# Full-array matmuls of two cross-attentions issued as two column halves, and the query projection moved up in the pass

## What was changed

`keys`, `values`, `spread_sums`, `add_up`, `spread_peaks`, `project_last` and `project` issue each matmul twice, for output partitions 0 to 63 and 64 to 127, with the matching 64 columns of the stationary operand. `queries` keeps its full-array matmul, moves from between the pieces K 5 and K 6 to ahead of `turn_peaks`, and waits until the last scores have been taken from its bank; ScalarE copies the queries out between V 6 and V 7. `turn_peaks` stays on the full array.

```diff
--- before.py
+++ after.py
@@ -247,6 +247,8 @@
         ACT_TURNS = tuple(kp for kp in range(NP) if kp not in DVE_TURNS)
         TURN_BANK = 4
 
+        HALVES = (slice(0, HD), slice(HD, P))
+
         def row(p):
 
             return p // PAIRS - START // PAIRS
@@ -362,8 +364,9 @@
                     if g % 2 == 0:
                         pe.wait_ge(context_in[g // 2], 16 * (batches_before + row(p)) + 16)
                     for i in range(DC):
-                        last = pe.matmul(c.ps[:, bank, :], W[:, 1, i, :], CT[:, i, g * KG:(g + 1) * KG],
-                                         start=(i == 0), stop=(i == DC - 1))
+                        for half in HALVES:
+                            last = pe.matmul(c.ps[half, bank, :], W[:, 1, i, half], CT[:, i, g * KG:(g + 1) * KG],
+                                             start=(i == 0), stop=(i == DC - 1))
                     last.then_inc(piece_done, 1)
 
                 def values(p, g):
@@ -371,9 +374,11 @@
                         pe.wait_ge(*loaded(p, wv_in))
                     for n in range(KG // P):
                         for i in range(DC):
-                            last = pe.matmul(c.ps[:, PIECE, n * P:(n + 1) * P],
-                                             CT[:, i, g * KG + n * P:g * KG + (n + 1) * P], W[:, 2, i, :],
-                                             start=(i == 0), stop=(i == DC - 1))
+                            at = g * KG + n * P
+                            for half in HALVES:
+                                last = pe.matmul(c.ps[half, PIECE, n * P:(n + 1) * P],
+                                                 CT[:, i, at + half.start:at + half.stop], W[:, 2, i, :],
+                                                 start=(i == 0), stop=(i == DC - 1))
                     last.then_inc(piece_done, 1)
 
                 def piece(m, which):
@@ -388,6 +393,8 @@
 
                 def queries(p):
                     pe.wait_ge(*loaded(p, wq_in))
+                    if not (isinstance(p, int) and p == START):
+                        pe.wait_ge(scores_kept, NP * p)
                     for i in range(DC):
                         last = pe.matmul(c.ps[:, QUERIES, 0:S], W[:, 0, i, :], c.XNT[:, i, bass.ds(row(p) * S, S)],
                                          start=(i == 0), stop=(i == DC - 1))
@@ -434,20 +441,24 @@
                     pe.wait_ge(summed, NP * m + (NP if scoring else LAST_SUMS))
                     if scoring:
                         pe.wait_ge(scores_kept, NP * (m + 1) + NP - 1)
-                    last = pe.matmul(c.ps[:, SUMS_SPREAD, :], c.ones[:, :], FOLD[:, :, :].rearrange("p a n -> p (a n)"),
-                                     start=scoring, stop=scoring)
+                    for half in HALVES:
+                        last = pe.matmul(c.ps[half, SUMS_SPREAD, :], c.ones[:, half],
+                                         FOLD[:, :, :].rearrange("p a n -> p (a n)"), start=scoring, stop=scoring)
                     if not scoring:
                         pe.wait_ge(late_summed, NP - LATE_SUMS - 1)
                         for n in range(2):
-                            last = pe.matmul(c.ps[:, SUMS_SPREAD, :], c.ones[:, :],
-                                             LATE[:, n, :, :].rearrange("p a j -> p (a j)"), start=False, stop=(n == 1))
+                            for half in HALVES:
+                                last = pe.matmul(c.ps[half, SUMS_SPREAD, :], c.ones[:, half],
+                                                 LATE[:, n, :, :].rearrange("p a j -> p (a j)"), start=False,
+                                                 stop=(n == 1))
                     last.then_inc(sums_spread, 1)
 
                 def add_up(m, kp):
                     pe.wait_ge(exp_done, NP * m + kp + 1)
                     for n in range(2):
-                        pe.matmul(c.ps[:, SUMS_SPREAD, :], c.ones[:, :], E[:, kp, :, n, :],
-                                  start=(kp == LAST_SUMS and n == 0), stop=False)
+                        for half in HALVES:
+                            pe.matmul(c.ps[half, SUMS_SPREAD, :], c.ones[:, half], E[:, kp, :, n, :],
+                                      start=(kp == LAST_SUMS and n == 0), stop=False)
 
                 def turn_peaks(p):
                     pe.wait_ge(peaked, 2 * NP * p + 2 * NP)
@@ -457,8 +468,10 @@
 
                 def spread_peaks(p):
                     pe.wait_ge(peaks_placed, p + 1)
-                    pe.matmul(c.ps[:, LOWER, :], c.ones[:, :], DIAG[:, :, :].rearrange("p a n -> p (a n)"),
-                              start=True, stop=True).then_inc(peaks_spread, 1)
+                    for half in HALVES:
+                        last = pe.matmul(c.ps[half, LOWER, :], c.ones[:, half],
+                                         DIAG[:, :, :].rearrange("p a n -> p (a n)"), start=True, stop=True)
+                    last.then_inc(peaks_spread, 1)
 
                 def project_last(m):
                     pe.wait_ge(w_out_in, 16 * m + 16)
@@ -468,9 +481,11 @@
                         else:
                             pe.wait_ge(o_kept, m + 1)
                         for qt in range(2):
-                            last = pe.matmul(c.ps[:, PROJECTED, qt * D:(qt + 1) * D],
-                                             OT[:, h * S + qt * P:h * S + (qt + 1) * P], WO[:, h, :],
-                                             start=(h == 0 and qt == 0), stop=(h == 1), skip_group_check=True)
+                            at = h * S + qt * P
+                            for half in HALVES:
+                                last = pe.matmul(c.ps[half, PROJECTED, qt * D:(qt + 1) * D],
+                                                 OT[:, at + half.start:at + half.stop], WO[:, h, :],
+                                                 start=(h == 0 and qt == 0), stop=(h == 1), skip_group_check=True)
                     last.then_inc(projected, 1)
 
                 def project(m):
@@ -478,9 +493,11 @@
                     pe.wait_ge(o_kept, m + 1)
                     for qt in range(2):
                         for h in range(2):
-                            last = pe.matmul(c.ps[:, PROJECTED, qt * D:(qt + 1) * D],
-                                             OT[:, h * S + qt * P:h * S + (qt + 1) * P], WO[:, h, :],
-                                             start=(h == 0), stop=(h == 1))
+                            at = h * S + qt * P
+                            for half in HALVES:
+                                last = pe.matmul(c.ps[half, PROJECTED, qt * D:(qt + 1) * D],
+                                                 OT[:, at + half.start:at + half.stop], WO[:, h, :],
+                                                 start=(h == 0), stop=(h == 1))
                     last.then_inc(projected, 1)
 
                 def sweep(m, attending, scoring, more_keys):
@@ -501,12 +518,13 @@
                         spread_sums(m, scoring)
                     if scoring:
                         piece(m, ("V", 6))
+                        if more_keys:
+                            queries(m + 2)
                         turn_peaks(m + 1)
                         piece(m, ("V", 7))
                         spread_peaks(m + 1)
                     if more_keys:
                         piece(m, ("K", 5))
-                        queries(m + 2)
                         piece(m, ("K", 6))
                     if attending and scoring:
                         project(m)
@@ -616,10 +634,10 @@
                             exponential(m, 2 * g + AHEAD + 1)
                     if scoring:
                         piece_out(m, ("V", 6))
+                        if more_keys:
+                            queries_out(m + 2)
                         piece_out(m, ("V", 7))
                         piece_out(m, ("K", 5))
-                        if more_keys:
-                            queries_out(m + 2)
                         piece_out(m, ("K", 6))
                         exponential(m + 1, 0)
                         exponential(m + 1, 1)
```

## The computation

```python
# layer 0: 8 heads of 64, no bias ("plain" in the rows)
q = (x @ Wq).reshape(B, N, 8, 64)
k = (context @ Wk).reshape(B, M, 8, 64)
v = (context @ Wv).reshape(B, M, 8, 64)
sim = einsum('bihd,bjhd->bhij', q, k) * 64 ** (-0.5)
out = einsum('bhij,bjhd->bihd', softmax(sim), v).reshape(B, N, 512)
x = x + out @ Wo + bo
# layer 1: 16 heads of 64, with a bias ("biased" in the rows)
scores = einsum('bhqd,bhkd->bhqk', q, k) * 256 ** (-0.5) + attn_bias
out = einsum('bhqk,bhkd->bhqd', softmax(scores), v)
x = x + out @ Wp.T
```

## Where the time went without the edit

| | plain, 180 to 240 us | biased, 1220 to 1340 us | whole span |
|---|---|---|---|
| profiled execution | | | 2074.77 us (span 2073.0) |
| PE busy | 59.75 of 60 us | 119.15 of 120 us | 1918.4 us (93%) |
| PEld busy (weight loads) | 40.26 us | 78.55 us | 1323.0 us (64%) |
| DVE busy | 41.53 us | 112.16 us | 1642.0 us (79%) |
| ACT busy | 35.86 us | 44.82 us | 837.0 us (40%) |
| POOL busy | 33.52 us | 63.52 us | 921.1 us (44%) |
| granted TensorE clock | 1.00 | 1.00 | 0.951 |

### Profiler output for the unedited kernel

How to read it: one execution, slowest core, us unless ns; L and a number is a source line. 1 busy time by engine, 2 the same in 40 slices (tenths; PEclk the granted TensorE clock), 3 DMA queues, 4 the chain that set the end, 5 groups by cost and what they waited for, 6 DMA issues and landing times. The chain is left out here.

```text
span 2073.0 us, 34534 instructions
## 1 busy us (share of the span) xinstructions
PE 1918.4 (93%) x12576; PEld 1323.0 (64%) x12578; DVE 1642.0 (79%) x2124; ACT 837.0 (40%) x1119; POOL 921.1 (44%) x434
## 2 busy tenths in 40 slices
PE   7999999999877969899999999999999999998737
PEld 4666666667447858866666666666666666666425
DVE  4566767667877446688999999999999999999873
ACT  3656655566431124414333343334333343333401
POOL 0346555475450024207554655547555565547300
PEclk9999999999978769999999999999999999999957
DMA  3000210000030033100000000020000000000000
GB/s 129 9 13 0 73 33 13 0 13 9 6 133 1 2 125 87 46 3 7 13 13 13 0 13 13 15 78 13 13 13 13 0 13 13 13 1 8 29 18 10
DMA packets 27734, 52.46 MB, mean 25 GB/s; under 512 B 4243, under 2 KB 15268, under 8 KB 27172
## 3 DMA queue, kind: packets, MB, share of 16 engines
q1 hardware_dynamic: 27216, 51.60, 7.5%
q10 hardware_dynamic: 468, 0.16, 0.0%
HBM read 51.23 MB, written 0.52 MB: 25 GB/s over the span
## 5 line engine op out<-in xcount | busy, mean ns | idle before, releaser
L343 POOL TENSOR_TENSOR biased_sums<-biased_sums,biased_scores 128x1024 f32<-128x1024 f32 x216 | 510.8, 2365 | 182.0 <-ACT biased_scores L603 165.5
L664 DVE TENSOR_TENSOR biased_scores<-ps,bias 128x1024 f32<-128x1024 f32 x256 | 311.3, 1216 | 52.2 <-PE ps L414 45.1
L678 DVE TENSOR_TENSOR ps<-ps,biased_scores 128x512 f32<-128x512 f32 x480 | 332.0, 692 | 4.1
L685 DVE TENSOR_TENSOR biased_scores<-biased_scores,ps 128x1024 f32<-128x1024 f32 x256 | 305.0, 1211 | 1.2 <-PE ps L460 1.2
L343 POOL TENSOR_TENSOR plain_sums<-plain_sums,plain_scores 128x1024 f32<-128x1024 f32 x104 | 245.8, 2363 | 80.6 <-ACT plain_scores L603 71.5
L374 PEld LDWEIGHTS ps<-weights_again,context_again 128*128 128x128 f32 x2048 | 238.9, 192 | 48.0 <-issue 34.0
L374 PE MATMUL ps<-weights_again,context_again 128*128 128x128 f32 x2048 | 261.3, 281 | 2.7 <-ACT biased_values L587 1.4
L414 PE MATMUL ps<-biased_queries,keys_again 64*128 64x256 f32 x2048 | 258.3, 391 | 5.8 <-DVE biased_scores L664 5.1
L603 ACT ACTIVATE biased_scores<-biased_scores 128x1024 f32<-128x1024 f32 x256 | 256.6, 1049 | 14.8 <-DVE biased_scores L685 13.8
L678 DVE TENSOR_TENSOR ps<-ps,plain_scores 128x512 f32<-128x512 f32 x240 | 167.3, 697 | 110.6 <-ACT plain_scores L598 105.7
L426 PE MATMUL ps<-biased_scores,biased_values 128*64 128x256 f32 x2048 | 250.5, 387 | 0.8 <-ACT biased_scores L603 0.4
(11 more groups left out here) (392 smaller groups left out, 2368.3 us busy)
## 6 DMA issues: line engine op xcount, KB each, us to landing
context<-in_ctx_t SPq DMA_DIRECT2D x8, 1024.0 KB, 5.2
context_again<-in_ctx_t SPq DMA_DIRECT2D x8, 1024.0 KB, 7.0
moe_w<-in_moe_w SPq DMA_DIRECT2D x32, 256.0 KB, 2.7
weights_again<-in_wqkv SPq DMA_DIRECT2D x45, 128.0 KB, 2.1
bias<-in_fside SPq DMA_DIRECT2D x1, 4096.0 KB, 15.9
biased_w_out<-in_w_out SPq DMA_DIRECT2D x16, 256.0 KB, 2.6
weights<-in_wqkv SPq DMA_DIRECT2D x21, 128.0 KB, 2.2
plain_w_out<-in_w_out SPq DMA_DIRECT2D x8, 256.0 KB, 2.6
```

The costliest lines, as they stand in the source:

```text
L343: pool.tensor_tensor(both(SUM[:, :, :, :]), both((E[:, 0] if kp == 1 else SUM)[:, :, :, :]), both(E[:, kp, :, :, :]), ALU.add).then_inc(su ...
L664: dve.tensor_tensor(E[:, kp, :, :, :].rearrange("p (h t) n j -> p h t (n j)", h=2), scores_bank(kp).rearrange("p (h t n) -> p h t n", h=2, ...
L678: ins = dve.tensor_tensor(to, highest, E[:, kp, :, n, :], ALU.max)
L685: dve.tensor_tensor(at, at, c.ps[:, LOWER, :].rearrange("p (a j) -> p a j", a=HQ).unsqueeze(2) .to_broadcast([P, HQ, 2, P]), ALU.add).then ...
```

## Measured

Change in run time: -1.6%.

The kernel after the change takes 2043.63 us (median of 4 runs, 2040.57 to 2048.80) against 2077.03 us before on the same chip: a ratio of 0.9835, 95% interval 0.9813 to 0.9856, so about 33 us less. The prediction had the side right and the size wrong (2066 us forecast). The profiled execution took 2046.66 us, with a span of 2044.9 us.

The account below looks back on a forecast made before the run. TensorE was taken to bound both cross-attentions. Saving 0.9 us a pass on switches, less the added wait, left 0.3 us in 8 plain and 0.6 us in 16 biased passes: about 12 us, so 2066 us, range 2040 to 2092.

Parts of the forecast that it names:

- the side: Whole kernel: faster by over 0.3% at chance 0.58, within 0.3% at 0.17, slower by over 0.3% at 0.25.
- about 0.1 us for a switch: Between pieces and weighing on TensorE: 11 division changes go, two come; nine times 0.1 saves 0.9 us a pass.
- a piece in halves should stream as long as a full one: Keys and values pieces on TensorE: issuing them in column halves was claimed to leave their streaming time unchanged.
- The wait that the change adds: K 5 to K 6, uncovered: 0.85 us for ScalarE; 0.6 us back per plain pass, 0.3 us lost per biased.
- some 6% of room on VectorE: Biased cross-attention: VectorE, busy 112.16 of 120 us, has only some 6% of room behind TensorE.
- The way to the other side: Halved values pieces held by instructions or loads: 38 us over 24 passes, so 2104 us; slower by over 0.3%: chance 0.25.

## Looking back

### Why the side was right and the size wrong

**The main cause: TensorE no longer changes its division between weighing and the pieces around it.** Weighing runs in column halves, the pieces of keys and values ran on the full array. A pass went from a piece to weighing eight times and from weighing to a piece three times; with the pieces in halves too, these eleven changes of the array's division (switches) are gone. With only the eleven pieces that stand among weighing and scores in halves, and everything else as before, the kernel took 2041.70 us against 2075.51, as fast as the full change (ratios 0.9842 and 0.9835). With only the five pieces at the end of the pass in halves, where that adds nine switches and removes one, it took 2093.43 us: slower by 0.9%. So halves pay through their neighbours. A smaller part of the gain is the halved piece itself, which is 0.05 to 0.08 us shorter where it follows scores.

**The step that failed: "about 0.1 us for a switch. Nine times 0.1 is 0.9 us a pass", beside "a piece in halves should stream as long as a full one".** The prediction took the price of a switch from one pair of rows, the length of a values piece ahead of weighing and ahead of another full-array group (1.98 and 1.88 us). That sees one side of the switch, and the halved piece's own gain was put at nothing. The distances between the starts of the groups, before and after, give all of it in a pass:

| from, to | times | before | after |
|---|---|---|---|
| values, weighing | 3 | 1.98 us | 1.80 us |
| keys, weighing | 4 | 1.91 us | 1.77 us |
| keys (after the projection), weighing | 1 | 1.81 us | 1.72 us |
| weighing, values | 3 | 1.88 us | 1.73 us |
| values (after weighing), scores | 3 | 1.98 us | 1.85 us |
| weighing (after a piece), scores | 5 | 1.88 us | 1.83 us |
| keys, sums | 1 | 1.82 us | 1.77 us |

Together that is 0.54 + 0.56 + 0.09 + 0.45 + 0.39 + 0.25 + 0.05 = 2.33 us a pass. Without the rounding it is 2.40 us: from the projection to the next sums the plain pass went from 55.35 to 52.95 us.

Two things are mixed in these rows: the keys piece of the last row loses no switch (scores in front and sums behind as before), and it fell all the same. In the first pass, which has no weighing, a piece stands between two groups of scores. The scores use row halves, so both sides keep a switch whether the piece is halved or not. Values and keys there, first before, then after:

```profile
33.34 2.05 PE L374 MATMUL ps<-weights,context 128*128 128x128 f32 x16
35.32 2.00 PE L414 MATMUL ps<-plain_queries,plain_keys 64*128 64x256 f32 x16
...
60.96 1.99 PE L365 MATMUL ps<-context,weights 128*128 128x512 f32 x4
62.88 2.00 PE L414 MATMUL ps<-plain_queries,plain_keys 64*128 64x256 f32 x16
```

```profile
32.74 1.97 PE L379 MATMUL ps<-weights,context 128*64 128x128 f32 x32
34.63 2.00 PE L421 MATMUL ps<-plain_queries,plain_keys 64*128 64x256 f32 x16
...
59.80 1.94 PE L368 MATMUL ps<-context,weights 128*64 128x512 f32 x8
61.66 2.00 PE L421 MATMUL ps<-plain_queries,plain_keys 64*128 64x256 f32 x16
```

The values piece went from 1.98 to 1.89 us and the keys piece from 1.92 to 1.86 us with no switch removed. Together with the steady passes of all traces, this separates the two effects in the time that a piece holds TensorE:

| piece | same division behind it | another division behind it |
|---|---|---|
| values, full array | 1.88 us | 1.98 us |
| values, halves | 1.80 us | 1.90 us |
| keys, full array | 1.82 us | 1.91 us |
| keys, halves | 1.77 us | 1.87 us |

All rows come from pieces behind scores but one: the full-array values with the same division behind them are V 6, which stands behind the sums. What stands in front matters too: behind the turned maxima a values piece held TensorE for 1.79 us on the full array and 1.80 us in halves, no gain. So the own gain of a values piece holds behind scores, and may be smaller elsewhere.

A switch costs the group before it 0.10 us, as the prediction had it, in either form of the piece. It also costs the group after it: with the eleven pieces in halves, weighing that follows the full-array piece behind the projection still takes 1.88 us to the scores, weighing that follows a halved piece 1.83 us. By itself a halved piece behind scores is 0.08 us (values) or 0.05 us (keys) shorter. As an estimate from these rows, six values pieces and five keys pieces make some 0.7 us of the 2.40, and the eleven switches the other 1.7 us, 0.15 us each.

The trace also shows something of how. Before, at the switch from values to weighing, the first weight load starts with the first matmul; after, at the same place without a switch, it starts 0.11 us ahead of it. PEld lines are the loads; first before, then after:

```profile
1273.33 0.41 PEld L426 LDWEIGHTS ps<-biased_scores,biased_values 128*64 128x64 f32 x6
1273.33 0.65 PE L426 MATMUL ps<-biased_scores,biased_values 128*64 128x256 f32 x4
```

```profile
1257.69 0.69 PEld L433 LDWEIGHTS ps<-biased_scores,biased_values 128*64 128x64 f32 x8
1257.80 0.82 PE L433 MATMUL ps<-biased_scores,biased_values 128*64 128x256 f32 x6
```

The Trainium skill ("TensorEngine Tiling (Array Packing)", Key Properties) says that a change of the tiling mode, not of the tile alone, drains the TensorE; this trace agrees in that a switch costs time, some 0.15 us. How that divides between emptying the array and a load that can't run ahead was not separated, and why a halved piece is shorter by itself was not tested either.

**The wait that the change adds was right in itself and nearly so in its effect.** The prediction expected a wait of 0.85 us between the keys pieces K 5 and K 6 at the end of the pass, once the queries no longer stand between them; it measures 0.86 us. The two gaps, V 6 to V 7 and K 5 to K 6, grew together from 1.72 to 2.36 us (2.3 forecast). From values piece V 6 to the projection the plain pass grew from 9.96 to 10.45 us, 0.5 us where 0.6 was forecast, and the biased pass from 10.09 to 10.46 us, 0.4 us where 0.3 was forecast. With the queries moved alone the kernel took 2083.74 us against 2075.51; with the halves and the queries left in their old place 2041.44 us, no different from the full change. The move adds nothing to the gain.

**The plain passes now add up:** 66.16 us, less the 2.40, plus the 0.5 at the end of the pass, is 64.3 us; measured 64.28. The prediction had less 0.9 and plus 0.6.

**The biased passes had a term that the prediction named but did not price: VectorE.** The same sum, 66.30 us less 2.40 plus 0.4, gives 64.3 us; measured is 64.96. The prediction spoke of some 6% of room on VectorE, and a saving of 2% on TensorE seemed to fit in it. But room as an average over the pass is not room at each place: late in the pass TensorE waits for VectorE to free the scores' banks (0.41 us, and the scores take 2.61 us in place of 1.93). With part of the running maxima left out in the biased passes, some 3 us of VectorE's work, the wait was gone, the biased pass took 64.28 us and the kernel 2032.07 us. So about 0.67 us in each of 14 steady passes, some 9 us, was given up to VectorE.

**The way to the other side did not open.** The fear was that a values piece in halves, with 32 loads and 32 matmuls, would be held by its instructions. In halves it holds TensorE for 1.89 us between two groups of scores, where the full-array piece took 1.98 us, and for 1.80 us ahead of weighing.

### What to carry to other kernels

List the divisions of TensorE's array in the order in which its groups run, and count each change: here it costs about 0.15 us with float32, 0.10 us in the group before it and the rest in the one after. A piece of full-array matmuls issued as column halves lost nothing by itself here (behind the scores it was 0.05 to 0.08 us shorter); it paid where its neighbours were in halves, and was a loss where they were not. Price a switch from both of its sides, and before adding the saving up over the passes, look for the place in the pass where the next engine has no slack; an average busy share doesn't show it.

### What was not expected of the hardware

- A full-array piece of values issued as 32 loads of 128 x 64 and as many matmuls of 128 columns held TensorE for 1.80 us, where 16 loads and 16 matmuls on the full array had held it for 1.98 us with the switch and 1.88 us without one: twice the instructions cost nothing that can be seen. The Trainium skill ("TensorEngine Tiling (Array Packing)", Key Properties) says that tiles can load weights and multiply in parallel. The trace agrees that loads overlap: 32 of 137 ns each would be 4.4 us one after another, in a piece of 1.80 us. But so do loads of the full array (16 of 192 ns, 3.1 us, in 1.88 us), so the rows don't show that the tiles are the reason.
- A full-array group that stands between two halved pieces pays on both sides, whatever its length. With only the five end pieces in halves, the spread maxima went from 0.86 to 1.06 us, the queries from 0.87 to 1.06 us and the projection from 1.73 to 1.93 us, some 0.2 us each for two switches; the sums, with a halved piece behind them alone, went from 0.86 to 0.95 us.
